# Numerators of the linear attention summed in the bank, in the query-only end of the kernel

### Which function is being tuned?

```python
q_prime = exp(q @ omega - 0.5 * sum(q * q))          # k_prime from k alike
k_sum = sum(k_prime, over n)
k_v = einsum('bhnm,bhnd->bhmd', k_prime, v)
denominator = einsum('bhnm,bhm->bhn', q_prime, k_sum)[..., None]
numerator = einsum('bhnm,bhmd->bhnd', q_prime, k_v)
out = numerator / (denominator + 1e-06)
x = layernorm(x + out @ Wout + bout)
x = layernorm(x + x @ weight.T + pooled(x) @ disha)
```

### What does the change do?

In the units that are `alone`, the heads lie W1 = 33 columns apart in the bank. The high features are multiplied by the high part, by the low part and the low features by the high part in three products into the same 33 columns (24 products a unit; before, 17). VectorE takes denominators and numerators from the bank itself. ScalarE's copy and VectorE's addition are not issued, and TensorE's wait for a free bank is for the division (`normed`) of the unit before the last.

```diff
--- before.py
+++ after.py
@@ -545,13 +545,17 @@
                     bank = bank_nm_of(b, c, i)
                     if bank is bank_kf:
                         wait(pe, "k_exp", 16 * B * CPB)
-                    wait(pe, "nm_sum", 8 * j + (max(i - 1, 0) if alone(b, c) else i))
+                    if alone(b, c):
+                        wait(pe, "nm_sum", 8 * LAST_Q)
+                        wait(pe, "normed", 8 * j + max(i - 1, 0))
+                    else:
+                        wait(pe, "nm_sum", 8 * j + i)
                     for hl in range(8):
                         h = 8 * u + hl
                         hh = G * (h % HPG) + h // HPG
                         pos = slice(P * (t % 2), P * (t % 2 + 1))
-                        at = WN * hl
-                        width = WN if hl < WIDE else W1
+                        at = W1 * hl if alone(b, c) else WN * hl
+                        width = WN if hl < WIDE and not alone(b, c) else W1
                         nc.tensor.matmul(bank[:, at:at + width], q_feat_hi[:, hh, pos], kv_both[:, h, 0:width],
                                          start=True, stop=False, skip_group_check=True)
                         if width == W1:
@@ -642,7 +646,7 @@
                     wait(act, "rstd2", TPC * j + i + 1)
                     nc.scalar.activation(rows[:, i, :], bank_of(b, c, "FF", i)[:, :], ACT.Identity, bias=shift[:, i % 2:i % 2 + 1],
                                          scale=rstd[:, i % 2:i % 2 + 1]).then_inc(S["z_done"], 1)
-                elif kind == "NM":
+                elif kind == "NM" and not alone(b, c):
                     m = 8 * j + i + 1
                     wait(act, "nm_done", m)
                     wait(act, "nm_sum", m - 1)
@@ -811,12 +815,16 @@
                     t, uu = i // 2, i % 2
                     m = 8 * j + i + 1
                     wait(dve, "nm_done", m)
-                    wait(dve, "nm_low", m)
                     wait(dve, "normed", m - 1)
-                    v.tensor_tensor(nm_f[:, :, :], units(bank_nm_of(b, c, i))[:, 0::2, :], nm_l[:, :, :],
-                                    ALU.add).then_inc(S["nm_sum"], 1)
-                    wait(dve, "nm_sum", m)
-                    v.tensor_scalar(den[:, 0, :], nm_f[:, :, DH:W1].rearrange("p h o -> p (h o)"), DEN_EPS,
+                    if alone(b, c):
+                        sums = units(bank_nm_of(b, c, i))[:, 0:8, :]
+                    else:
+                        sums = nm_f
+                        wait(dve, "nm_low", m)
+                        v.tensor_tensor(nm_f[:, :, :], units(bank_nm_of(b, c, i))[:, 0::2, :], nm_l[:, :, :],
+                                        ALU.add).then_inc(S["nm_sum"], 1)
+                        wait(dve, "nm_sum", m)
+                    v.tensor_scalar(den[:, 0, :], sums[:, :, DH:W1].rearrange("p h o -> p (h o)"), DEN_EPS,
                                     None, ALU.add).then_inc(S["den_done"], 1)
                     wait(dve, "den_done", m)
                     v.reciprocal(den[:, 1, :], den[:, 0, :]).then_inc(S["rec_done"], 1)
@@ -824,7 +832,7 @@
                     if uu == 0:
                         wait(dve, "at_done", TPC * j + t)
                     v.tensor_tensor(attn[:, 256 * uu:256 * (uu + 1)].rearrange("p (h d) -> p h d", d=DH),
-                                    nm_f[:, :, 0:DH],
+                                    sums[:, :, 0:DH],
                                     den[:, 1, :].rearrange("p (h o) -> p h o", o=1).to_broadcast([P, 8, DH]),
                                     ALU.mult).then_inc(S["normed"], 1)
                 elif kind == "AT":
```

### Where does the old version spend its time?

How to read it: one execution, slowest core, us unless ns; L and a number is a source line. 1 busy time by engine, 2 the same in 40 slices (tenths; PEclk the granted TensorE clock), 3 DMA queues, 4 the chain that set the end, 5 groups by cost and what they waited for, 6 DMA issues and landing times.

```text
span 2514.4 us, 54598 instructions
## 1 busy us (share of the span) xinstructions
PE 2376.0 (94%) x21000; PEld 1323.5 (53%) x21000; DVE 1935.5 (77%) x3896; ACT 1271.5 (51%) x2305; POOL 464.3 (18%) x522
## 2 busy tenths in 40 slices
PE   5888999999999999999999999999999999997887
PEld 2444555555555555555555555555555555554443
DVE  5556778787778878787787877878877887877786
ACT  2434555555555555555555555555555555554443
POOL 2010212221111222121222111122212122211111
PEclk9999999999999999999999999999999999999998
DMA  5222332332332332233233233323323323322221
GB/s 173 66 63 69 94 93 70 102 94 67 97 90 80 88 103 76 78 94 93 70 102 95 70 93 90 85 83 102 83 72 103 88 68 102 96 70 61 62 80 43
DMA packets 158929, 214.11 MB, mean 85 GB/s; under 512 B 19312, under 2 KB 119760, under 8 KB 154448
## 3 DMA queue, kind: packets, MB, share of 16 engines
q1 hardware_dynamic: 158672, 210.63, 30.0%
HBM read 74.24 MB, written 33.55 MB: 43 GB/s over the span
## 4 chain that ended last, share of the span: by engine, by line
PE 77%; DVE 10%; issue 5%; ACT 4%; SPq 2%; DMA 1%; POOL 1%; DVEq 0%; ACTq 0%; POOLq 0%
PE bank_a L437 23%; PE bank_y L437 20%; PE bank_x L437 13%; PE bank_qf L535 4%; PE bank_kf L481 4%; PE bank_x L572 4%; PE kv_ps L507 2%; DVE k_feat_lo L776 2%; PE bank_nm L555 2%; SPq L356 2%; ACT k_feat L629 1%; PE kv_ps L513 1%; DVE nm_f L816 1%; PE bank_a L450 1%; PE bank_nm L560 1%
## 5 line engine op out<-in xcount | busy, mean ns | idle before, releaser
L629 ACT ACTIVATE k_feat<-bank_kf 128x512 f32<-128x512 f32 x512 | 305.7, 597 | 245.7 <-PE bank_kf L481 245.1
L776 DVE TENSOR_TENSOR k_feat_lo<-k_feat 128x512 bf16<-128x512 f32 x512 | 372.1, 727 | 74.4 <-ACT k_feat L629 70.6
L638 ACT ACTIVATE q_feat<-bank_qf 128x512 f32<-128x512 f32 x512 | 305.1, 596 | 129.7 <-PE bank_qf L535 120.3
L783 DVE TENSOR_TENSOR q_feat_lo<-q_feat 128x512 bf16<-128x512 f32 x512 | 347.5, 689 | 27.1 <-ACT q_feat L638 24.6
L899 POOL TENSOR_TENSOR rstd<-mean_var,minus_half 128x1 f32<-128x1 f32 x128 | 82.4, 643 | 1269.1 <-DVE mean_var L854 1269.1
L880 POOL TENSOR_TENSOR xt_lo<-xt_f,xt_hi 128x512 f16<-128x512 f32 x132 | 167.0, 1294 | 448.4 <-DVE xt_hi L680 431.3
L886 POOL TENSOR_TENSOR rows<-rows,bias_out 128x512 f32<-128x512 f32 x128 | 173.9, 1360 | 315.7 <-DMA rows<-x 307.8
L481 PE MATMUL bank_kf<-omega_s,stack_k 98*128 98x128 f16 x2048 | 200.7, 220 | 19.1 <-DMA stack_k<-half_norm 10.4
L481 PEld LDWEIGHTS bank_kf<-omega_s,stack_k 98*128 98x128 f16 x2048 | 146.1, 98 | 113.2 <-issue 26.3
L507 PE MATMUL kv_ps<-v_both,k_feat 128*128 128x65 f16 (+1 forms) x2048 | 182.2, 190 | 11.8 <-DVE k_feat_lo L776 10.5
L654 ACT ACTIVATE at_hi<-bank_x 128x512 f16<-128x512 f32 x112 | 66.9, 597 | 248.5 <-PE bank_x L572 248.4
(11 more groups left out here) (163 smaller groups left out, 5202.9 us busy)
## 6 DMA issues: line engine op xcount, KB each, us to landing
xt_f<-xt SPq DMA_DIRECT2D x33, 1024.0 KB, 5.0
stack_k<-t_hi_k SPq DMA_DIRECT2D x256, 128.0 KB, 2.4
rows<-x SPq DMA_DIRECT2D x128, 256.0 KB, 2.9
out<-rows SPq DMA_DIRECT2D x128, 256.0 KB, 2.0
stack_q<-t_hi_q SPq DMA_DIRECT2D x240, 128.0 KB, 2.4
stack_k<-t_lo_k SPq DMA_DIRECT2D x128, 128.0 KB, 2.4
stack_q<-t_lo_q SPq DMA_DIRECT2D x120, 128.0 KB, 2.4
stack_k<-t_hi_q SPq DMA_DIRECT2D x16, 128.0 KB, 3.1
```

The lines of the kernel that those rows point to most:

```text
L629: nc.scalar.activation(k_feat[:, i % 2, :], bank_kf[:, :], ACT.Exp, scale=1.0 / WS).then_inc(S["k_exp"], 1)
L638: nc.scalar.activation(q_feat[:, 2 * pair:2 * pair + 2, :], bank_qf[:, :].rearrange("p (e n) -> p e n", e=2), ACT.Exp, scale=1.0 / WS).the ...
L776: v.tensor_tensor(k_feat_lo[:, u, :], k_feat[:, u, :], k_feat_hi[:, u, :], ALU.subtract).then_inc(S["kfl"], 1)
L783: v.tensor_tensor(q_feat_lo[:, at, :], q_feat[:, at, :], q_feat_hi[:, at, :], ALU.subtract).then_inc(S["qfl"], 1)
```

### What were the times without the change?

| | before |
|---|---|
| median of 3 runs | 2515.36 us (2514.74 to 2518.56) |
| profiled execution, its own time | 2516.29 us |
| its span in the profile | 2514.4 us |
| TensorE busy in the span | 2376.0 us (94%) |
| VectorE busy | 1935.5 us (77%) |
| ScalarE busy | 1271.5 us (51%) |
| from 2320 to 2380 us: TensorE, VectorE, ScalarE busy | 49.34, 46.33, 27.41 of 60 us |
| from 2380 to 2440 us: TensorE, VectorE, ScalarE busy | 53.51, 49.41, 27.20 of 60 us |

### Faster or slower?

The kernel now needs 0.57% less time.

| | before | after |
|---|---|---|
| median | 2516.96 us (4 runs, 2514.74 to 2518.57) | 2501.19 us (4 runs, 2499.02 to 2503.0) |
| ratio to before | | 0.9943, 95% interval 0.9928 to 0.9958 |
| span of the profiled execution | 2514.4 us | 2500.6 us |

The ratio is worth 14.3 us (0.0057 x 2517), between 10.6 and 18.1 us. The prediction's sum was 7.2 us: right in direction, half of the size.

The account below looks back on a forecast made before the run. In the last 235 us the latency of matrix product, copy, sum and division, and VectorE's queue behind it, was taken to bound; 8.9 (addition) + 1.4 (copy) - 3.1 (extra products) = 7.2 us saved, giving 2508.2 us, range 2501 to 2514.

Parts of the forecast that it names:

- What bounds: Last 235 us: neither TensorE nor VectorE is full; TensorE, working in order, waits 14.7 us for divided numerators before transposing.
- The place that is read: VectorE's denominators and division now read the bank: nothing taken, from addition's 0.43 us there against usual division's 0.44.
- The addition: VectorE's addition removed in 32 units: 14.7 us in all, 3.8% of the chain over 235 us, 8.9 us saved.
- The copy: ScalarE's copy of 0.36 us removed per unit, absent from the chain's leading lines: allowed 1.4 us saved.
- TensorE's extra products: 24 matrix products a unit in place of 17: 6.2 us more in all, half on the path, 3.1 us lost.
- The bank that comes free later, after the division: TensorE's next but one unit mostly stands behind transposes that wait for that division anyway: nothing.

### Why the forecast had the direction right and half the size

The main cause of the 14.3 us is VectorE's time between the numerators and TensorE's transposes, and by the middle values the larger part of that is not the addition that was removed but where the denominators and the division read. In the kernel before they read nm_f, the sums that VectorE had written to SBUF, and where one of them met GpSimd's addition of the bias to the rows it was held: at worst the denominators, 8 elements, took 1.09 us instead of 0.17, and the division 1.21 instead of 0.42. Together the long ones took 7.2 us more than their usual durations in the trace. In the changed kernel both read the bank in which TensorE sums, and no long one is left. With the addition put back into the changed kernel the time was 9.6 us below the kernel before; with the two reads turned back to SBUF as well it was 1.0 us below (ratio 0.9996, 0.9986 to 1.0006). So by the middle values the reads are worth 8.6 us and the addition 4.7. The intervals allow some 4 to 13 us for the reads and up to 10 us for the addition; one trace of each kernel, measured from the same mark ahead of the changed part, gives 5.7 and 3.3 us. The cause of the stalls was shown from the other side too: GpSimd's addition cut to one column made the kernel before 7.3 us faster (4.5 to 10.1) and took all long divisions away, and it did nothing for the changed kernel (ratio 0.9942 against 0.9943).

This agrees with the Trainium skill, SBUF — State Buffer, section "SBUF: two separate sides": VectorE and GpSimd share a pair of ports to SBUF under an exclusive lock, which a VectorE instruction needs when it has two SBUF inputs (against a GpSimd instruction that reads SBUF) or runs in a 2-port mode, and whoever comes second waits for the whole instruction of the other. Here the division had nm_f and den as two SBUF inputs and was held; with the bank as one input it is not. The denominators had one SBUF input and were held too; whether they ran in a 2-port mode no run here shows. Those that began at 2360.95 us ended at 2362.03. GpSimd's two additions began at 2360.74 and took 2.49 us together, so by an even split, an estimate, the first of them had ended just before, at 2361.98. The reciprocal, which reads and writes SBUF, stayed at 0.20 us beside GpSimd's work, so not every instruction from SBUF to SBUF is held.

The measured 2501.2 us lie at the very edge of the forecast's range of 2501 to 2514 us. With the largest term left out, that the time fell inside it is in part luck. Point by point:

- What bounds. The forecast said that TensorE works in order and stands still for the divided numerators, 14.7 us in all. This held: that wait is 1.0 us after the change, and the chain that ended last no longer passes through VectorE between the numerators and the transposes looked at.
- The place that is read. The forecast took nothing for reading denominators and numerators from the bank, since it took the usual division at 0.44 us (the median in the trace is 0.425) and an addition from the bank at 0.43. This is the step that failed. It set the usual value in place of the mean: the group's mean was 520 ns, and the denominators' 289 ns against a usual 172, and what made some of them long was not asked. It left out 8.6 us by one pair of runs and 7.3 us by the cut of GpSimd's addition, about as much as the whole forecast gain.
- The addition. Forecast at 8.9 us, from its 3.8% share of one stretch of the chain; measured 4.7 us by the middle values and 3.3 us in one trace of each kernel. The step was probably oversized, though the intervals do not rule out 8.9 us. A likely reason, which no run shows apart: once the stalls beside it are gone, less of VectorE is on the path. With all of the addition back and no stalls, TensorE's wait for attn is 4.7 us, not 14.7.
- The copy. Forecast at 1.4 us; with ScalarE's copy put back and waited for, the changed kernel lost 3 us by the middle values (ratio 0.9955, 0.9936 to 0.9974, against 0.9943), which can't be told from 1.4 or from nothing. It was no main cause: without any copy, but with the addition and the reads from SBUF, the kernel was as slow as before.
- TensorE's extra products. Forecast at 3.1 us on the path. With 8 of the 24 products of a unit left out, no time was gained (ratio 0.9951, 0.9935 to 0.9968), and the profiled execution had a lower mean granted clock in this end, 0.93 against 0.95. The products are not a large cost, but whether they cost nothing or 3 us stays open.
- The bank that comes free later, after the division. Forecast at nothing; in the changed kernel no wait of TensorE for it shows, as forecast.

The addition taken too high hid part of the reads left out: 8.9 + 1.4 - 3.1 was forecast, and what was measured apart is 4.7 for the addition and 8.6 for the reads, 13.3 us together, with 1.0 us (between 3.5 gained and 1.5 lost) left for the copy and the products together.

### What carries over to other kernels?

Where the mean of a group lies above what most of its instructions take, look at the long ones in time order beside the other engines before pricing it: here two instructions that look too small to matter held the largest term. When VectorE and GpSimd work at the same time, letting VectorE take its operand from a bank can be worth more than the instruction it saves. Taking GpSimd's work away from VectorE's critical stretch brought the kernel before 7.3 us when that work was left out; moving it elsewhere was not tried. A term's share of the critical chain is better taken as the most that its removal may bring than as its price; here a share worth 8.9 us brought about 4.7.

### What did the runs show of the hardware that was not expected?

- GpSimd's addition of 128x512 (about 1.25 us each) held a VectorE tensor_scalar on 8 SBUF elements for 0.91 us and a division with two SBUF inputs for 0.79 us, but not a reciprocal of 8 elements from SBUF to SBUF (0.20 us throughout), nor the same denominators and divisions once they read a bank (at most 0.168 and 0.426 us).
- TensorE's granted clock in this end of the kernel differs from profile to profile: means of 0.93, 0.95 and 0.98 over the same 225 us in three kernels of nearly the same work, with 236.6, 236.0 and 231.0 us from the same mark to the last instruction. That it differs between executions of one kernel is seen over the whole span: with ScalarE's copy put back, one execution had a mean of 0.994 and took 2496.3 us, the other four 0.990 or 0.991 and 2502.9 to 2505.2 us. Differences of 2 or 3 us between single profiles in such a stretch say nothing by themselves.
